# Summing a scan's states by accumulating fp32 transposes instead of identity matmuls, with D times u as one more term

### Which function is being tuned?

```python
A = -jnp.exp(A_log)
B = jnp.einsum('bsh,nh->bsn', input, W_B)
C = jnp.einsum('bsh,nh->bsn', input, W_C)
...
def step(x, t):
    a_t, b_t, c_t, u_t = t
    x = a_t * x + b_t * u_t[..., None]
    y = jnp.einsum('bn,bhn->bh', c_t, x) + D * u_t
    return (x, y)
...
h = h + _L0_attn_ref(_layernorm(h, axis=-1), ...)
```

### Which lines change?

Each sum now takes eight fp32 transposes, one for each tile of 128 channels and 125 tokens. They accumulate in bank 7, so the sum comes out with tokens on partitions. After the last sum of a half, four more transposes add D times u, which ScalarE has computed in place. VectorE adds the bank to h, one half of the channels at a time, and takes the statistics after the second half. The separate step that transposed y is gone, and so are its entries in the scheduler's table; the scheduler's costs for the sums are new as well.

```diff
+        add(("UD", b), (ACT, 1.9, ("F_f", b), ("F_b", b)))
...
-            add(("SUM", b, i), (PE, 1.72, ("SC", b, 2 * i + 2), ...
+            add(("SUM", b, i), (PE, 1.3 if i % 8 == 7 else 0.87, ("SC", b, 2 * i + 2), ...
+                only_if(i % 8 == 7, ("UD", b))),
...
-            add(("YQ", b, q), (DVE, 0.8, ("SUM", b, 8 * q + 7)))
-        for j in range(2):
-            add(("Y", b, j), (PE, 0.5, ("YQ", b, 0), ("YQ", b, 1)), (DVE, 1.3), banks={banks_of_b[j]: (("Y", b, j), DVE)})
+            add(("YQ", b, q), (DVE, 2.1 if q else 0.7, ("SUM", b, 8 * q + 7)))
...
             def sum_states(b, i):
 
                 if i == GROUPS:
-                    pe.wait_ge(y_dve[b], 2)
+                    pe.wait_ge(y_dve[b], 1)
                 elif i == 0 and b > 0:
-                    pe.wait_ge(y_dve[b - 1], KC)
+                    pe.wait_ge(y_dve[b - 1], 2)
...
-                for k in range(2):
-                    last = mm(bank[YBANK][:, 0:2 * SEQ], ident[:, :], sx_pairs[slot // 2][:, :, k, :],
-                              start=i % GROUPS + k == 0, stop=i % GROUPS == GROUPS - 1 and k == 1)
+                last_of_half = i % GROUPS == GROUPS - 1
+                for cc in range(2):
+                    for k in range(2):
+                        for j in range(NT):
+                            col0 = (NT * j + cc) * P
+                            last = mm(bank[YBANK][0:TK, col0:col0 + P], sx[slot + cc][:, k * SEQ + j * TK:k * SEQ + (j + 1) * TK], ident[:, :],
+                                      is_transpose=True, start=i % GROUPS + cc + k + j == 0, stop=False)
+                if last_of_half:
+                    pe.wait_ge(ud_act[b], KC * (b + 1))
+                    for cc in range(2):
+                        for j in range(NT):
+                            col0 = (NT * j + cc) * P
+                            last = mm(bank[YBANK][0:TK, col0:col0 + P], u[b][:, 2 * (i // GROUPS) + cc, j * TK:(j + 1) * TK], ident[:, :],
+                                      is_transpose=True, start=False, stop=cc + j == 2)
                 last.then_inc(sum_ps, 1)
-
-            def transpose_y(b, j):
...
+            def scale_u(b):
+
+                act.wait_ge(dtu_dve[b], b + 1)
+                act.wait_ge(pb_ps[b], b + 1)
+                for c in range(KC):
+                    A(u[b][:, c, :], u[b][:, c, :], ACT.Copy, scale=dcol[:, c:c + 1]).then_inc(ud_act[b], 1)
...
-            def skip(b, q):
+            def add_y(b, q):
 
                 dve.wait_ge(sum_ps, (b * STEPS + HALF * (q + 1)) // 2)
-                for cc in range(2):
-                    c = 2 * q + cc
-                    V.scalar_tensor_tensor(u[b][:, c, :], u[b][:, c, :], dcol[:, c:c + 1], bank[YBANK][:, cc * SEQ:(cc + 1) * SEQ], ALU.mult, ALU.add)\
-                        .then_inc(y_dve[b], 1)
-
-            def add_y(b, j):
-                take(yt_ps[b])
-                then(V.tensor_tensor(hB[b][:, j, :], bank[OWN[b][j]][0:TK, :], hB[b][:, j, :], ALU.add))
-                dve.sem_inc(bank_free[OWN[b][j]], 1)
-                link(V.bn_stats(st[b][:, j, :], hB[b][:, j, :]))
+                part = hB[b][:, :, q * 2 * P:(q + 1) * 2 * P]
+                V.tensor_tensor(part, bank[YBANK][0:TK, :].rearrange("p (j n) -> p j n", j=NT), part, ALU.add).then_inc(y_dve[b], 1)
+                if q == 1:
+                    dve.wait_ge(y_dve[b], 2)
+                    for j in range(NT):
+                        link(V.bn_stats(st[b][:, j, :], hB[b][:, j, :]))
```

More of the change, by code:

```diff
@@ L21 @@
 STAGES = {"T": "T_in T_s T_n T_v T_e T_h T_l T_ln",
-          "F": "F_z F_p F_b F_d F_e F_f",
[1 row of a table removed]
+          "F": "F_z F_p F_b F_d F_e F_f UD",
[1 row of a table added]
           "A": "A_la A_l A_t GU Gl Qb Qp Dn",
@@ L103, in step_table @@
                 banks={6: (("SC", b, 2 * i + 2), DVE)})
-            add(("SUM", b, i), (PE, 1.72, ("SC", b, 2 * i + 2), only_if(b and i == 0, ("YQ", 0, 1)), only_if(i == 8, ("YQ", b, 0))),
+            add(("SUM", b, i), (PE, 1.3 if i % 8 == 7 else 0.87, ("SC", b, 2 * i + 2), only_if(b and i == 0, ("YQ", 0, 1)), only_if(i == 8, ("YQ", b, 0)),
+                only_if(i % 8 == 7, ("UD", b))),
                 banks={7: (("YQ", b, i // 8), DVE)} if i % 8 == 0 else None)
         for q in range(2):
-            add(("YQ", b, q), (DVE, 0.8, ("SUM", b, 8 * q + 7)))
-        for j in range(2):
-            add(("Y", b, j), (PE, 0.5, ("YQ", b, 0), ("YQ", b, 1)), (DVE, 1.3), banks={banks_of_b[j]: (("Y", b, j), DVE)})
-        add(("A_la", b), (DVE, 0.5, ("Y", b, 0), ("Y", b, 1)), (POOL, 2.5))
-        add(("A_l", b), (DVE, 4.5, ("A_la", b), ("Y", b, 0), ("Y", b, 1), ("WM", 1)))
+            add(("YQ", b, q), (DVE, 2.1 if q else 0.7, ("SUM", b, 8 * q + 7)))
+        add(("A_la", b), (DVE, 0.5, ("YQ", b, 1)), (POOL, 2.5))
+        add(("A_l", b), (DVE, 4.5, ("A_la", b), ("YQ", b, 1), ("WM", 1)))
         for j in range(2):
@@ L198 @@
 ONE_BY_ONE = ("WC", "WP", "WK", "T_s", "T_n", "T_v", "T_e", "T_h", "F_z", "F_p", "F_b", "F_d", "F_e", "F_f",
-              "A_t", "GU", "Qb", "X_t", "KV", "A1", "Qv", "O", "Y")
+              "A_t", "GU", "Qb", "X_t", "KV", "A1", "Qv", "O")
 SIGNAL_US, WINDOW_US = 0.2, 0.3
@@ L420, in audio_tower @@
         mv_dve, rs_pool, z_dve = sem2("mv_dve"), sem2("rs_pool"), sem2("z_dve")
-        zt_ps, pj_ps, pb_ps, dt_ps, abs_act, lg_act, bc_ps, decay_act, c_ps, yt_ps = (
-            shared(n) for n in ("zt_ps", "pj_ps", "pb_ps", "dt_ps", "abs_act", "lg_act", "bc_ps", "decay_act", "c_ps", "yt_ps"))
+        zt_ps, pj_ps, pb_ps, dt_ps, abs_act, lg_act, bc_ps, decay_act, c_ps, ud_act = (
+            shared(n) for n in ("zt_ps", "pj_ps", "pb_ps", "dt_ps", "abs_act", "lg_act", "bc_ps", "decay_act", "c_ps", "ud_act"))
         pj_act, bc_act, bc_dve, dtx_act, dt_dve, dtu_dve = (
@@ L697, in sum_states @@
                 slot = (b * STEPS + 2 * i) % SLOTS
-                for k in range(2):
-                    last = mm(bank[YBANK][:, 0:2 * SEQ], ident[:, :], sx_pairs[slot // 2][:, :, k, :],
-                              start=i % GROUPS + k == 0, stop=i % GROUPS == GROUPS - 1 and k == 1)
-                last.then_inc(sum_ps, 1)
-            def transpose_y(b, j):
[L704 to L710, removed]
+                last_of_half = i % GROUPS == GROUPS - 1
[12 more added lines that the diff above has]
+                                      is_transpose=True, start=False, stop=cc + j == 2)
+                last.then_inc(sum_ps, 1)
             def transpose_xq(b, j):
@@ L862, in _ @@
             walk(pe, "tensor", {"T_s": scores, "T_v": transpose_v, "T_e": transpose_e, "T_h": weigh_values, "F_z": transpose_z, "F_p": project, "F_b": project_bc,
-                      "F_d": step_sizes, "BB": spread_b, "C": spread_c, "SUM": sum_states, "Y": transpose_y, "A_t": transpose_xq,
+                      "F_d": step_sizes, "BB": spread_b, "C": spread_c, "SUM": sum_states, "A_t": transpose_xq,
                       "GU": gate_up, "Qp": transpose_pq, "Dn": down, "X_t": transpose_x1, "KV": key_value, "Qt": query,
@@ L1061, in _ @@
             walk(act, "scalar", {"T_s": softmax, "T_v": copy_v, "T_e": copy_e, "T_h": copy_h, "F_z": copy_u, "F_p": copy_proj, "F_b": copy_bc, "F_d": copy_steps,
-                       "F_e": softplus_log, "BB": copy_bb, "E": decays, "A_t": copy_xq, "GU": silu_tanh, "Gl": square_last, "Qb": quantise,
+                       "F_e": softplus_log, "UD": scale_u, "BB": copy_bb, "E": decays, "A_t": copy_xq, "GU": silu_tanh, "Gl": square_last, "Qb": quantise,
                        "Qp": copy_pt, "X_t": copy_x1, "KV": norms, "X2_t": copy_x2, "H": lookup, "WA": weight_abs, "WT": ternary, "WC": to_fp16, "WK": sum_rest}, seen)
@@ L1342, in _ @@
             dve.sem_inc(decay_zero, 1)
-            walk(dve, "vector", {"T_s": score_max, "T_n": normalise, "T_l": statistics_h, "T_ln": norm_h, "F_b": split_bc, "F_e": softplus_max, "F_f": step_inputs, "SC": scan, "YQ": skip,
-                       "Y": add_y, "A_la": statistics, "X1a": statistics, "X2a": statistics, "A_l": quantise_x, "GU": gate_times_up, "Gl": quantise_scale, "Qb": quantised, "Dn": add_down,
+            walk(dve, "vector", {"T_s": score_max, "T_n": normalise, "T_l": statistics_h, "T_ln": norm_h, "F_b": split_bc, "F_e": softplus_max, "F_f": step_inputs, "SC": scan, "YQ": add_y,
+                       "A_la": statistics, "X1a": statistics, "X2a": statistics, "A_l": quantise_x, "GU": gate_times_up, "Gl": quantise_scale, "Qb": quantised, "Dn": add_down,
                        "X1": norm_x1, "KV": add_bias_kv, "KP": key_times_value, "A1": inverse_norms, "Qv": column_gates,
```

### Where does the old version spend its time?

How to read it: one execution, slowest core, us unless ns; L and a number is a source line. 1 busy time by engine, 2 the same in 40 slices (tenths; PEclk the granted TensorE clock), 3 DMA queues, 4 the chain that set the end, 5 groups by cost and what they waited for, 6 DMA issues and landing times. The chain is left out here.

```text
span 446.2 us, 4230 instructions; the slowest of 8 cores (443.6 to 446.2 us)
## 1 busy us (share of the span) xinstructions
PE 322.5 (72%) x1304; PEld 183.6 (41%) x1304; DVE 299.0 (67%) x446; ACT 232.1 (52%) x382; POOL 207.8 (47%) x310
## 2 busy tenths in 40 slices
PE   0639594479579556267587484499999899989990
PEld 0215251233244122133232243264684468567770
DVE  1256368997999989999899975967665424352111
ACT  0245849779557877346678565466360324234320
POOL 1000200985757067929578846735732562244320
PEclk9976967599869878859888867879999999999996
DMA  4944710205218210002202225010000000000002
GB/s 126 263 192 158 266 70 1 94 0 189 95 35 292 94 51 1 0 0 95 94 0 95 76 99 203 27 67 0 0 1 1 1 1 1 0 2 0 1 3 95
DMA packets 6374, 31.12 MB, mean 70 GB/s; under 512 B 588, under 2 KB 1088, under 8 KB 3530
## 3 DMA queue, kind: packets, MB, share of 16 engines
q1 hardware_dynamic: 6346, 30.79, 20.3%
HBM read 29.76 MB, written 1.02 MB: 69 GB/s over the span
## 5 line engine op out<-in xcount | busy, mean ns | idle before, releaser
L699 PE MATMUL bank<-sbuf,ident 128*128 128x500 f32 x96 | 56.9, 726 | 0.0
L668 PE MATMUL bank<-bc,pick 96*128 96x250 bf16 x96 | 21.2, 314 | 48.1 <-DVE sbuf L1148 35.8
L1381 POOL TENSOR_TENSOR sbuf<-sbuf 128x500 f32<-128x500 f32 x24 | 33.7, 1433 | 35.5 <-DVE sbuf L1139 24.4
L1381 POOL TENSOR_TENSOR sbuf<-s1buf,sbuf 128x500 f32<-128x500 f32 x24 | 31.1, 1320 | 34.4 <-DVE s1buf L1139 17.5
L1155 DVE TENSOR_TENSOR_SCAN sbuf<-bank,sbuf 128x500 f32<-128x500 f32 x32 | 37.8, 1186 | 0.5 <-DVE tbuf L1204 0.4
L668 PEld LDWEIGHTS bank<-bc,pick 96*128 96x128 bf16 x96 | 7.7, 106 | 70.7 <-DVE sbuf L1148 46.0
L1389 POOL TENSOR_SCALAR rB<-mv 125x2 f32<-125x2 f32 x10 | 3.2, 322 | 70.8 <-DVE mv L1088 70.5
L1148 DVE TENSOR_TENSOR sbuf<-sbuf,bank 128x500 f32<-128x500 f32 x48 | 31.0, 646 | 1.7 <-PE bank L668 1.7
L699 PEld LDWEIGHTS bank<-sbuf,ident 128*128 128x128 f32 x96 | 20.7, 238 | 16.2 <-issue 15.6
L1155 DVE TENSOR_TENSOR_SCAN sbuf<-wout,sbuf 128x500 f32<-128x500 f32 x16 | 24.1, 1506 | 0.4 <-DVE tbuf L1204 0.2
L1155 DVE TENSOR_TENSOR_SCAN wout<-wout 128x500 f32<-128x500 f32 x16 | 22.4, 1403 | 1.0 <-DVE tbuf L1204 1.0
(11 more groups left out here) (269 smaller groups left out, 879.7 us busy)
## 6 DMA issues: line engine op xcount, KB each, us to landing
stage<-w_t SPq DMA_DIRECT2D x8, 1024.0 KB, 5.8
stage<-gate_t SPq DMA_DIRECT2D x4, 1024.0 KB, 19.0
stage<-up_t SPq DMA_DIRECT2D x4, 1024.0 KB, 7.2
stage<-down_t SPq DMA_DIRECT2D x4, 1024.0 KB, 5.8
win<-w_in SPq DMA_DIRECT2D x1, 3072.0 KB, 12.4
wout<-w_out SPq DMA_DIRECT2D x1, 1024.0 KB, 5.8
tbuf<-x SPq DMA_DIRECT2D x1, 1000.0 KB
win<-x SPq DMA_DIRECT2D x1, 1000.0 KB
```

The costliest lines, as they stand in the source:

```text
L668: last = mm(bank[n][:, k * SEQ:(k + 1) * SEQ], one_hot, bc[b][:, :], start=True, stop=True)
L699: last = mm(bank[YBANK][:, 0:2 * SEQ], ident[:, :], sx_pairs[slot // 2][:, :, k, :], start=i % GROUPS + k == 0, stop=i % GROUPS == GROUPS ...
L1381: G.tensor_tensor(sx[step % SLOTS].rearrange("p (s n) -> p s n", s=2), dtu[b][:, c, :].unsqueeze(1).to_broadcast([P, 2, SEQ]), bb[:, 2 * g ...
```

### What were the times without the change?

| what | value |
|---|---|
| time, median of 3 runs | 449.43 us (449.18 to 451.75) |
| span of the profiled execution, slowest core | 446.2 us |
| spans of all cores in it | 443.6 to 446.2 us |
| TensorE busy | 322.5 us (72%) |
| VectorE busy | 299.0 us (67%) |
| ScalarE busy | 232.1 us (52%) |
| GpSimd busy | 207.8 us (47%) |
| mean granted TensorE clock, core 7 | 0.868 |

### What was expected?

VectorE was to set the pace to about 258 us and TensorE to be the limit after 290 us; 1.7 plus about 1 us (first stream) and about 2 us (second), given as 4.5 us, led to 445.0 us, 8 in 10 between 439 and 452.

### What happened to the run time?

Slower: a run takes 1.8% more time than it did.

The kernel became slower: 458.06 us (median of 4 runs) against 449.53 us beside it on the same chip, a ratio of 1.0179 (95% interval 1.0142 to 1.0216). On a second chip, beside the experiments, the same kernel stood at 1.0096 (1.006 to 1.0132). The kernel after took nearly the same on both chips, 458.06 and 457.86 us; it is the kernel before that differed, 449.53 and 452.51 us. It is slower on both. Disturbed executions are left out of all ratios, so they need not equal the quotient of the medians.

A forecast was written before the change was run, and what follows sets the result against it.

The forecast's parts named there:

- All of which should reach the end: Behind the second scan: the whole 4.5 us saved was to shorten the kernel, giving 445.0 us.
- 4.5 us that the edit takes from VectorE and from the end of the second scan: In the scans: 1.7 plus about 1 us for the first stream, about 2 us for the second.
- whatever brings the end of the scan forward moves that stage and the end with it: After 290 us, where TensorE is the limit: an earlier second scan finish should move the full stage and the end.
- TensorE's idle time from 268 to 290 us: Between the stages: TensorE works 10.3 of 22 us because the second stream is still finishing its scan on VectorE.
- The chain from the last sum to the aggregate of the statistics: End of second scan: loses 0.87 and 0.72 us, a hop and interleaving, gains 0.4 us: about 2 us.
- The 2.7 us that were to come from the first stream: First stream's scan: 1.7 us of VectorE multiply-adds with D, plus about 1 us it waited for transposes.
- The way to the other side: In the scans: a replanned, worse interleaving makes VectorE wait some 5 us more than saved, about 454 us; slower 0.20.
- The cost of a sum: TensorE in the scans: two matmuls of 0.42 us, 0.85 us; eight transposes the same, so nothing gained there.
- this saving moves nothing in the scans: TensorE in the scans: cheaper summing gains nothing, as that stage has slack on TensorE anyway.

### Why was the prediction wrong?

The prediction was 445.0 us, 1% faster; measured were 458.06 us, 1.8% slower.

**The main cause is the order of the late blocks.** The change touched only the scan, but the scheduler, with cheaper sums and without the transposes of y, gave all later blocks a new order. With the changed instructions and, from the second stream's feed-forward network on, the old order, that of the kernel before (249 of 790 entries), the kernel took 449.0 us, 0.9917 of the time before on its chip; with the changed instructions and its own order it took 458.06 us, 1.0179 (457.86 us and 1.0096 on a second chip). The old instructions in the new order took 1.0301.

**"All of which should reach the end" is the step that failed.** The prediction added up 4.5 us that the edit takes from VectorE and from the end of the second scan (its terms make 4.7 us), and let them run through an unchanged TensorE stage behind, on the ground that whatever brings the end of the scan forward moves that stage and the end with it. The stage did not stay unchanged, and an earlier end of the scan did not bring it forward.

With the new order the second stream's statistics were done 11.4 us earlier (261.7 against 273.1 us), and the kernel ended 9.2 us later. Between 290 and 390 us TensorE works 90.5 us in it, and 96.3 us with the old late order put back.

An earlier end of the scan does not by itself move the stage either. With the changed instructions, the new order in the scans and the old one behind them, the input of the second stream's next block was ready 11.6 us earlier than with the old order throughout, and its first gate tile began 0.6 us earlier (288.41 against 289.00 us), since TensorE's order puts it behind the first stream's last down product, which had been pushed back. The two kernels took 449.0 and 449.13 us. The prediction put TensorE's idle time from 268 to 290 us down to the scan; but in the kernel before the statistics are done by 273.4 us, and the next 15 us go to the norm and rounding of the second stream, which the edit does not shorten.

Of the gain itself, at most 0.8% is to be seen: with the old order throughout the changed instructions took 0.9922 (0.9894 to 0.995). The chain from the last sum to the aggregate of the statistics, predicted to lose 2 us, lost about 2.9 (from 6.5 to 3.6 us in the kernel after). The 2.7 us that were to come from the first stream show nowhere in the trace: with the old order the last scan step of the second stream begins at 261.9 us, in the kernel before at 260.7 us, on another chip. And the 0.8% hangs on the clock: the cores of the kernel before took 448.5 us on average at a mean granted clock of 0.82 to 0.84, 444.5 us at 0.86 to 0.88, and with the changed instructions in the old order they took 444.4 us at 0.79 to 0.83. Whether the lower clock ate the rest of the gain was not tried.

**The way to the other side was named, but in the wrong stage.** The prediction gave 0.20 to a slower kernel and named a new plan as the strongest way there, some 454 us, by waits of VectorE in the scans. The scans did not suffer: the new early order with the old late one took 0.9917, the old order throughout 0.9922. What suffered are the blocks of both streams that share TensorE later:

| instructions, order | first stream's key-value products begin | first stream's lookup transposes | second stream's lookup transposes | span end | ratio |
|---|---|---|---|---|---|
| before | 300.1 | 362.1 | 398.5 | 446.2 | 1 |
| after | 311.0 | 381.7 | 394.1 | 455.4 | 1.0179, 1.0096 |
| after, old order | 299.2 | 362.8 | 399.2 | 446.9 | 0.9922 |
| after, old late order | 300.0 | 363.6 | 400.0 | 447.9 | 0.9917 |
| after, old early and new late order | 320.8 | 390.9 | 403.3 | 464.0 | 1.0328 |
| after, old order, gate tiles first | 313.7 | 370.5 | 406.9 | 454.6 | 1.0018 |
| after, old order, lookups late | 302.8 | 384.1 | 396.6 | 457.1 | 1.0095 |

(Times in us of the slowest core's profile; each ratio is against the kernel before on its own chip; the row of the kernel before is from the first chip. "Old order" is that of the kernel before.) In the old order the first stream's lookups begin some 36 us ahead of the second's, and they fill TensorE while the second stream waits for its gates and its norm. In the new order all gate and up tiles of the second stream go first, the first stream falls back beside it (12 us between the two), and both wait at the same time. Each of the two pieces was put alone into the old order: the tiles first cost 1.0%, with 5.3 us of TensorE idle from 290 to 340 us where there was none; the first stream's lookups behind the second stream's products cost 1.7%, with waits of 2.31, 2.52 and 2.85 us and 60.5 instead of 47.7 us left after the second stream's last transposes. Together they make 2.7 of the 4.1% that the late order costs behind the old early order; where the rest comes from was not tried.

**The cost of a sum was misread.** The prediction took a sum for two matmuls of 0.42 us and said that transposes cost the same. A sum is four recorded matmuls: the profile before has 96 and 32 for 32 sums, and the row of 1.69 us that was read as two sums is one. The lines of the kernel before, and then those of the kernel after:

```profile
L699 PE MATMUL bank<-sbuf,ident 128*128 128x500 f32 x96 | 56.9, 726 | 0.0
...
L699 PE MATMUL bank<-wout,ident 128*128 128x500 f32 x32 | 17.8, 686 | 5.9 <-DVE wout L1148 5.9
```

```profile
L703 PE MATMUL bank<-ident,sbuf 128*125 128x128 f32 x192 | 36.7, 356 | 0.0
...
L703 PE MATMUL bank<-ident,wout 128*125 128x128 f32 x64 | 11.5, 339 | 1.9 <-DVE wout L1157 1.9
...
L710 PE MATMUL bank<-ident,sbuf 128*125 128x128 f32 x8 | 1.4, 305 | 0.0
```

The sums fell from 74.7 to 48.2 us of TensorE. The scheduler's table says the same (1.72 to 0.87 us), and that should have warned that its order would move; which of its new entries moved it most was not tried. That this saving moves nothing in the scans, where VectorE sets the pace, was forecast; no run separates it from the other changes.

**A lower clock in the scans is not the cause; behind them it carries most of the loss.** With the same order, the granted clock from 160 to 210 us went from 0.76 to 0.62 and from 210 to 258 us from 0.85 to 0.76, and that kernel was no slower. Behind the scans the clock follows the waits: in the run with the first stream's lookups late, TensorE did sixteen products of one column, stood for 2.52 us, and took 5.78 us for eight matmuls; a group later it took 3.60 us for eight of the same. This is how waits of a few us cost more than themselves. From 268 us to the end the kernel after and the one with the old late order do the same 778 matmuls; the kernel after takes 7.5 us longer, and in 6.4 of them TensorE is busy (158.9 against 152.5 us), at a mean granted clock, behind 290 us, of 0.91 against 0.95.

### What carries over to other kernels?

Where a list scheduler orders several engines, a new cost in its table is a change of the whole kernel: compare the orders of the engines behind the edit before adding up a gain, and test the edit with the old order held fixed. The urgencies in the table had been set with the old costs; whether others would mend the new order was not tried. Before counting on an earlier end of a stage, look at what the next engine's order puts ahead of the work that becomes ready: here a lead of 11.6 us became 0.6. The two streams served each other while they were out of step, with 36 us between their lookups; the order that left 12 us between them cost 1.8% or more. And waits on TensorE are to be counted with the matmuls behind them, which ran longer.

### What did the runs show of the hardware?

Accumulating fp32 transposes ran at either clock level: in the kernel after eight took 1.91 us at 205.82 us, after TensorE had stood for 3.59 us, and 1.04 us at 224.13 us, with gate and up tiles before and behind. The granted clock was 0.50 in the first stretch (205.8 to 207.8 us) and 1.00 in the second (224.1 to 225.2 us), so these are the levels of 1.2 and 2.4 GHz. The Trainium skill ("TensorE: Matmul & The Clock Gate", Part 4: PE-mode transpose) says of transposes in one kernel that the full clock does not engage for them. The row of 1.04 us shows transposes at full clock among other matmuls, so the sentence does not hold for them there. The lower clock of the scans at the same order would fit it, but the sums are also shorter and leave TensorE idle for longer; whether transposes alone would bring the clock up no run shows.

An fp32 matmul of 128x500 leaves two records here: the kernel before writes two for each of its 32 sums, and its profile has 128. An fp32 transpose leaves one: the kernel after writes eight for a sum, and its profile has 256. Who prices a step by dividing a row by its count has to count what the program writes first.
